# Row scores one head later, and the turn of a group's shift half a slot later, in a fused attention and expert kernel

**Profile.** How to read it: one execution, slowest core, us unless ns; L and a number is a source line. 1 busy time by engine, 2 the same in 40 slices (tenths; PEclk the granted TensorE clock), 3 DMA queues, 4 the chain that set the end, 5 groups by cost and what they waited for, 6 DMA issues and landing times.

```text
span 594.0 us, 9550 instructions
## 1 busy us (share of the span) xinstructions
PE 539.4 (91%) x3213; PEld 284.8 (48%) x3213; DVE 404.4 (68%) x883; ACT 306.9 (52%) x622; POOL 189.1 (32%) x264
## 2 busy tenths in 40 slices
PE   3968998999899899998979899989999999999996
PEld 2434654654555335334533456544445555444442
DVE  6737557748766794977487777657876656678841
ACT  1413654566554484775754344645565545444454
POOL 6432658224331600212242233211144331043201
PEclk9978999999999899999997799999999999999999
DMA  6364535223331333452244132404268667232311
GB/s 166 107 204 137 155 99 160 74 72 113 104 89 55 114 105 103 116 168 87 60 125 125 57 111 84 126 17 137 68 181 256 208 196 218 71 103 77 107 55 35
DMA packets 45249, 68.97 MB, mean 116 GB/s; under 512 B 9561, under 2 KB 38418, under 8 KB 42514
## 3 DMA queue, kind: packets, MB, share of 16 engines
q1 hardware_dynamic: 40770, 55.38, 31.5%
q0 software_dynamic: 4224, 12.59, 6.8%
q10 hardware_dynamic: 208, 0.40, 0.2%
HBM read 44.99 MB, written 23.07 MB: 115 GB/s over the span
## 4 chain that ended last, share of the span: by engine, by line
PE 70%; DVE 16%; ACT 4%; issue 4%; DMA 4%; POOL 1%; SPq 1%; ACTq 0%; DVEq 0%; POOLq 0%
PE OB L1657 13%; PE R L1535 10%; PE R L1421 9%; PE SC L1607 9%; PE ST L1630 7%; DVE neg_max L1097 5%; PE R L1436 5%; PE SC L1612 4%; PE R L1521 3%; PE ST L1636 2%; PE R L1549 2%; PE R L1481 2%; PE SC L1617 2%; DVE rest L1078 1%; DVE stats L1046 1%
## 5 line engine op out<-in xcount | busy, mean ns | idle before, releaser
L1097 DVE TENSOR_REDUCE neg_max<-SC 128x1 f32<-128x512 f32 x256 | 171.2, 687 | 85.3 <-PE SC L1607 83.7
L958 ACT ACTIVATE prob<-ST 128x512 f32<-128x512 f32 x256 | 136.7, 598 | 114.5 <-PE ST L1630 114.0
L1657 PE MATMUL OB<-prob,VS 128*32 128x512 f32 (+2 forms) x1024 | 107.9, 494 | 0.1
L1607 PE MATMUL SC<-KS,QS 96*128 96x512 bf16 x256 | 99.2, 395 | 8.2 <-DVE neg_max L1097 6.4
L961 ACT ACTIVATE prob<-ST 128x512 f32<-128x512 f32 (+1 forms) x128 | 67.8, 542 | 43.8 <-PE ST L1636 43.5
L1630 PE MATMUL ST<-QS,KS 98*128 98x512 bf16 x256 | 78.2, 382 | 2.3 <-ACT prob L958 2.2
L767 POOL TENSOR_SCALAR_AFFINE_SELECT prob<-prob 128x512 f32<-128x512 f32 x64 | 40.7, 636 | 122.4 <-ACT prob L961 122.3
L1105 DVE TENSOR_REDUCE neg_max<-SC 128x2 f32<-128x512 f32 x64 | 44.1, 689 | 30.5 <-PE SC L1617 29.8
L1102 DVE TENSOR_REDUCE neg_max<-SC 128x1 f32<-128x128 f32 (+1 forms) x128 | 39.5, 350 | 24.3 <-PE SC L1617 24.0
L1612 PE MATMUL SC<-KS,QS 96*128 96x256 bf16 (+1 forms) x256 | 47.4, 267 | 8.6 <-DMA KS<-scratch 4.2
L752 POOL TENSOR_TENSOR parts<-rest,parts 128x512 bf16<-128x512 f32 x32 | 37.2, 1165 | 42.1 <-ACT parts L880 25.8
(11 more groups left out here) (164 smaller groups left out, 777.9 us busy)
## 6 DMA issues: line engine op xcount, KB each, us to landing
scratch<-parts SPq DMA_DIRECT2D x96, 128.0 KB
QS<-scratch SPq DMA_DIRECT2D x42, 256.0 KB, 3.2
KS<-scratch SPq DMA_DIRECT2D x42, 256.0 KB, 3.8
x_sorted<-ys SPq DMA_DIRECT2D x24, 128.0 KB, 3.1
xs<-x_sorted SPq DMA_DIRECT2D x12, 256.0 KB, 5.3
y_sorted<-ys SPq DMA_DIRECT2D x12, 256.0 KB, 5.2
QS<-scratch SPq DMA_DIRECT2D x12, 128.0 KB, 2.8
w_exp<-in_L_ffn_W_experts SPq DMA_DIRECT2D x6, 256.0 KB, 3.8
```

The costliest lines, as they stand in the source:

```text
L958: act.activation(prob[:, u % 2, e, :], src[:, :], ACT.Exp, scale=SCALE).then_inc(s_prob, 1)
L1097: dve.tensor_reduce(own_max[:, i, head:head + 1], bank[:, :], AX.X, ALU.max, negate=True).then_inc(s_max, 1)
L1607: pe.matmul(bank[:, :], Q[0:SHIFT_ROW, head, i * P:(i + 1) * P], K[0:SHIFT_ROW, head, :], start=True, stop=True).then_inc(s_sc_ps, 1)
L1657: mm = pe.matmul(OB[VW * i:VW * (i + 1), columns], VS[s % 3][:, kt, v:v + VW], p_of, start=(kt == 0), stop=(kt == NT - 1), skip_group_chec ...
```

**Timings so far.**

| | before |
|---|---|
| median of 3 runs | 596.26 us (593.82 to 598.36) |
| profiled execution, its own time | 596.0 us, span 594.0 us |
| TensorE matmul (PE) busy | 539.4 us, 91% of the span |
| VectorE (DVE) busy | 404.4 us, 68% |
| ScalarE (ACT) busy | 306.9 us, 52% |
| GpSimd (POOL) busy | 189.1 us, 32% |
| chain that ended last | PE 70%, DVE 16%, ACT 4%, issue 4%, DMA 4% |

**Task.**

```python
h = take(W_tok, x)                                   # x: 4 x 512 tokens, D = 256
h = h + local_attn(layernorm(h), Wq, Wk, Wv, Wo)      # 16 heads of 16, windows of 128, one window back
y = layernorm(h)
q, k, v = split(y @ W_qkv + b_qkv)                    # 16 heads of 16
s = einsum('bqhd,bkhd->bhqk', q, k) / 4
a = softmax(s, axis=-1)                               # full attention over 512 keys
attn_out = einsum('bhqk,bkhd->bqhd', a, v)
gate = softmax(y @ W_gate + b_gate); top_g, top_i = top_k(gate, 2)     # 8 experts
moe_out = sum over the two chosen experts of gate * (y @ W_experts[e] + b_experts[e])
out = h + attn_out + moe_out
```

**Modification.** In full stages row scores run five heads ahead of the slot instead of six. In slots of a full stage, and in the last four slots of a stage ahead of one or behind one, the shift of the next group is turned in the first half of the fourth slot of a group, where it was in the second half of the third. The other slots of local stages keep the first half of the third slot. ScalarE's copy and SyncE's DMAs follow the turn.

```diff
-LEAD = (7, 6)
+LEAD = (7, 5)
...
 def shift_turned(s, u):
 
-    if u % 4 == 2 and (u < 12 or s < LAST):
+    of_full = FULL in (STAGES[s][0], STAGES[min(s + (u >= 12), LAST)][0])
+    if u % 4 == 2 + of_full and (u < 12 or s < LAST):
         return G * s + u // 4 + 1
     return None
-
-
-def shift_half(s, u):
-
-    return 1 if u == 14 and FULL in (STAGES[s][0], STAGES[min(s + 1, LAST)][0]) else STAGES[s][0]
...
     if s > START:
-        if t % 2 == shift_half(s, t // 2) and shift_turned(s, t // 2) is not None:
+        if t % 2 == 0 and shift_turned(s, t // 2) is not None:
             jobs.append(("shift", shift_turned(s, t // 2), 0))
...
-                    if shift_turned(s, u) is not None and shift_half(s, u) == 0:
+                    if shift_turned(s, u) is not None:
                         copy_shift(shift_turned(s, u))
...
-                    if shift_turned(s, u) is not None and shift_half(s, u) == 1:
-                        copy_shift(shift_turned(s, u))
```

**Effect.** Slower: a run takes 1.5% more time than it did.

| | before | after |
|---|---|---|
| median | 596.34 us (593.82 to 598.51, 6 runs) | 604.52 us (603.0 to 607.23, 6 runs) |
| ratio to before | | 1.0147, 95% interval 1.0122 to 1.0173 |
| profiled span | 594.0 us | 600.9 us |
| PE busy | 539.4 us | 539.5 us |
| DVE busy | 404.4 us | 404.8 us |

The account below looks back on a forecast made before the run. TensorE was taken as the bound, busy 91% of the span. Costs of 8 us and 3 us less 3 us given back made +8 us, shaded to +7 us for overlapping waits: 603 us, range 593 to 613.

Parts of the forecast that it names:

- TensorE is the bound: In these stages TensorE is busy 91% of the span, in program order, so waits before score tiles are hardly made good.
- The cost around the first full stage: Six groups turned in or beside the first full stage, where slots are short, cost about 1.3 us each, together 8 us.
- The turn wait: At the turn in slot 4g+3, TensorE will often wait 0.3 to 0.7 us for VectorE to have the shift ready.
- the eleven groups of the later full stages: Groups in later full stages, with slots near 5 us, cost about 0.3 us each, 3 us.
- The transfer: Copy and landing of the turned shift before the next group's first score take 3 to 4 us; 2.3 us are left.
- What is given back: Spreading the next full stage's rows as 20, not 24, over seven local slots returns 3 us of maxima and bank waits.

**Why the prediction was right, and which of its terms were off.**

The forecast was 603 us in a range of 593 to 613, and slower by over 1% as the likeliest outcome. Measured were 604.52 us and +1.47% (1.22% to 1.73%). The direction and both mechanisms (waits at the turn, waits for the transfer) were right. That the number came so close is in part luck, as two errors in the sum pulled against each other.

**The main cause.** With row scores only five heads ahead, a group's last row tile was computed at the very end of one slot and its shift turned at the front of the next. From the start of that tile TensorE had 1.0 us of work up to the turn (the tile, two score tiles and the next row tile), but the shift, for which VectorE takes one more maximum of 0.69 us and two small operations, could be turned only 1.7 us after that start. TensorE, whose instructions run in order, idled 0.5 to 1.4 us at 12 of the 17 turns that the change moved, 0.8 us in the mean; it idled longest (1.25 and 1.39 us) where VectorE had other work to finish ahead of that last maximum. Before, none of these 17 turns waited for the shift; two waited, 1.0 and 0.6 us, for an addition to `h` by VectorE. TensorE's waits for the shift at turns went from 4.9 to 14.9 us. A kernel that differed from the changed one only in row scores one tile further ahead (21 tiles instead of 20) had 4.8 us of turn waits and took 1.0042 times the time of before, instead of 1.0147. So that one tile is worth 6.3 us of the 8.8 us that the ratio 1.0147 stands for.

**The prediction was right that TensorE is the bound, so that a wait there is not made good.** Its busy time stayed (539.4 and 539.5 us), and the sum of its waits rose by 6.9 us, just as the span did.

**The cost around the first full stage, forecast as 8 us for six groups, came out at its size, partly by luck.** Turns waited 0.67, 0.67 and 1.25 us and first scores 3.32, 1.18, 1.08 and 0.77 us there, together 8.9 us. The forecast had 1.3 us for each group, from a turn wait and a transfer that doesn't fit. By group it was 3.32, 0.67, 0.67, 2.43, 1.08 and 0.77 us, and in two groups the transfer did fit. The 3.32 us had a cause that the prediction did not look at: the group's shift DMAs had come to stand in SyncE's program behind six writes of 128 KB (4.06 us of issuing). With the DMAs put ahead of the writes again, this wait was 1.13 us and the kernel took 1.0093 times the time of before. Without the 2.2 us that this order costs, the six groups would come to about 6.7 us (an estimate).

**The turn wait was read too small from the prediction's own numbers.** It had the shift ready 1.8 us after the last tile's start and 1.0 us of TensorE's work in between, which leaves 0.8 us, and wrote 0.3 to 0.7 us. Measured were 0.8 us in the mean of the 12 that waited.

**The step that was too small: the eleven groups of the later full stages at 0.3 us each, 3 us.** Nine of them waited at the turn for VectorE, 0.47 to 1.39 us each and 7.0 us together, and none waited for a DMA. I had taken the longer slots of these stages as relief. They relieve the transfer only. The stretch between the last tile and the turn holds two score tiles and a row tile however long the slot is. The two turns without a wait had 1.0 us of expert products on TensorE between the last row tile and the turn.

**The transfer was sized too large.** I took 3 to 4 us from ScalarE's copy to landed rows, leaning on 4.8 us in a local stage. In the kernel after, the landing at that place took up to 3.5 us, twice the median. With SyncE free and a median landing the whole was 2.6 us: the copy started at 281.34, the two DMAs were issued from 281.61, and the waiting score ran at 283.98. The profile gives a median of 1.7 us from issue to landing. The Trainium skill, in "DMA: Bandwidth & Descriptors", section "Anatomy of one DMA — SWDGE (gpsimd) path", puts the fixed cost of a DMA on GpSimd's path near 2.0 us whatever its size. These 4 KB transfers go from SyncE's queue instead and agree roughly, at 1.7 us. With 768 KB of writes just ahead in SyncE's program, landing took up to 3.4 us.

**What is given back was also too small in the sum.** I credited 3 us and the other waits fell by 9.1 us: 2.9 us at row tiles waiting for maxima and 6.2 us in many small waits for VectorE and ScalarE. With the late turn and the old lead of six heads, the waits for maxima were 6.0 us again, so this part comes from the shorter lead. The small waits were not just taken over by the new turn waits. All waits other than those for the shift and its DMAs were 43.2 us before and 34.1 us after, and still 35.5 us with the lead of 21 tiles, where the turn waits were back at 4.8 us. The late turn with the old lead had 39.7 us of them and a lead of 22 tiles with the old turn 39.4 us, so each half of the change brings a part. The two errors, 4 us too little for the later groups and 6 us too little given back, pulled against each other.

**The two halves of the change.** The late turn with the old lead took 600.74 us against 595.93 us, with 5.6 us of DMA waits and no new turn waits; its ratio is 1.0115 with a wide interval (1.002 to 1.0209). The lead shortened to 21 tiles beside that turn took 597.9 us. The last tile, from 21 to 20, takes it to the measured outcome. The full lead of 20 tiles with the old turn can't be tried, as the turn would stand ahead of the last tile that it needs.

**What to carry to other kernels.**

When a result is made by another engine and taken up by the bound one, count the bound engine's work between the last input and the use, and set it against the other engine's queue plus its operations. The length of the slot around them says nothing. A margin short by 0.8 us, met 12 times, cost more here than the one long wait of 3.3 us, and one tile of lead removed nearly all of it. When a step moves to a later slot, look at what then stands ahead of it in the issuing engine's program, as with the six writes here.

**What the runs showed that was not expected.**

A transfer of 4 KB landed 1.7 us after its issue in the median, but 3.4 us after it behind six writes of 128 KB from the same queue, and at most 2.1 us with the writes behind it. The order on SyncE was worth about 2 us on one wait (3.32 to 1.13 us): 0.8 us of later issue, the rest of later landing. Six writes ahead did not always slow the landing as much. In the kernel with the late turn and the old lead, issued 1.2 us after the last of them, it took 2.6 us at most, and two landings of 3.5 us in the changed kernel had no six writes just ahead. What else slows them stays open.

A lead of 22 tiles with the turn in its old place, which looks safer than 21 with the late turn by the count of TensorE's work, had 10.5 us of turn waits against 4.8 us (5.6 against 0.6 us without the local stages ahead of 190 us). In the last stage its turns came right behind VectorE's expert additions of 0.87 us.
